# Attention keys in packed 32-row slots, scores and maxima on 32-row matmul tiles, one maximum over both key halves

## The chip, the cores and the metric
The kernel runs on one Trainium2 chip with 8 cores. Each core computes its own 512 tokens of the output (half of one of four sequences) and shares nothing with the others. The time of a run is the device time of the slowest core, in microseconds.

## What is computed
x has the shape (4, 1024, 128), all in float32:

```python
x = x + 0.5 * ffn(layernorm(x))     # 8 experts, top 2, hidden size 512, gelu
x = x + attention(layernorm(x))     # 16 heads of 8, rotary embedding, softmax, output matrix
x = x + 0.5 * ffn(layernorm(x))     # the same weights
```

The attention, for each sequence:

```python
q, k, v = (heads(x @ W + b) for W, b in ((Wq, bq), (Wk, bk), (Wv, bv)))   # (16, 1024, 8)
q, k = apply_rope(q), apply_rope(k)
attn = softmax(q @ k.T / sqrt(8))
out = (attn @ v).merge_heads() @ Wo + bo
```

## The kernel before
A core runs three phases, one behind the other: the first FFN over all 1024 tokens of its sequence in two chunks (`ffn_phase`, first=True), the attention of its 512 own queries over the 1024 keys (`attention_phase`), and the second FFN over its own 512 tokens. Each phase is a Block: its engines start together, and they wait for each other by semaphores written out by hand. What an engine does, and in what order, is the order of the lines in its function.

*Layout of queries and keys.* The 16 heads are in G = 4 groups of HG = 4. Queries and keys are split in a high and a low fp32r part, and the product of a head is high*high + low*high + high*low, so each of the 8 dimensions takes three rows; with a fourth for the maximum a head has a slot of 32 rows. The queries of a group are one tile of 128 rows (`query`), four slots below each other. The keys of a group are four planes of 128 rows and 512 columns for each half of the tokens: plane j has the keys of head j in slot j and zeros in the other rows (`own_keys`, `keys`). A matmul of plane j with the whole query tile so gives the product of head j alone. Row 3 of each dimension holds ones in the slot and meets minus the maximum in `query_max`. DVE, ACT and POOL fill planes with zeros and ones (`slot_rows`, line 254, from the constants, or `fill`, line 1254); SP places the rows by DMA (`place_keys`, line 267: three DMAs for each head and half; `place_queries`, line 260: three).

*Maxima.* Softmax takes a maximum over all keys for each query. For each group there are 4 heads x 4 query tiles x 2 key halves = 32 units: a matmul of 128 queries with 512 keys into one PSUM bank and a reduction by DVE (`neg_max_part`). `max_columns` (line 1297) joins the halves, TensorE transposes the result (`turn_max`) and `queries_with_max` adds it to the queries. The maxima of group g+1 are made beside the scores of group g.

*The end of the first FFN.* For group 0 the maxima over the own half start early: OWN_FIRST = 8 of 16 units, six of them between the last two second products (`own_maximum`, line 1022).

*The start of attention* (the list `start`, line 1120): five own maxima, the transposes of the normalised other tokens (`turn_xn`), the two key projections of the other half, the values of both halves, three own maxima, 16 maxima of the other half, and `turn_max`. `BUSY` (line 50) says how many keep-busy matmuls (128 x 128 x 512, their result unused) go before a unit: 5 before the first own maximum, 7 before `turn_xn`, 3 before the projection, 2 before own maxima 13 to 15, 3 before every fourth maximum of the other half, 1 before each other of them, 6 before `turn_max`. Two units of group 1 (EARLY) are made ahead of it.

*The loop.* For each group: 16 positions of two scores (128 keys x 512 queries, line 1525), each position with two or three maxima of the next group (`take`, `a_uses`); after every second position the four heads' sums of a key block (line 1537: an output of 32 rows for each head, fp32). ACT makes an exp of each score (line 1426), in group 3 of two at once (line 1431). The eight PSUM banks are one for the sums and a ring of seven: three for scores, four for maxima. Group 3 has no maxima beside it.

## Time and profile before
Device time: median 350.9 us of 3 runs (349.96 to 351.15). The profiled execution's slowest core (4) has a span of 348.7 us from its first to its last instruction; the others 345.1 to 348.0.

| stretch, us | what | granted clock | PE busy | DVE busy | ACT busy |
|---|---|---|---|---|---|
| 0 to 147.5 | first FFN | 0.90 | 123.2 | 127.0 | 82.4 |
| 147.5 to 185.9 | start of attention, to the first score | 0.82 | 34.5 | 26.0 | 9.6 |
| 185.9 to 262.1 | groups 0 to 2 | 1.00 | 75.7 | 65.7 | 51.2 |
| 262.1 to 282.2 | group 3 | 1.00 | 19.2 | 2.8 | 16.0 |
| 282.2 to 348.7 | end of attention, second FFN | 0.99 | 58.4 | 52.9 | 39.6 |

PE is TensorE's matmuls, PEld its weight loads, DVE VectorE, ACT ScalarE, POOL GpSimd, SP SyncE. Matmuls are pipelined, so their pitch (from start to start) says more than their duration. A clock of 1.00 is 2.4 GHz, 0.50 is 1.2 GHz.

### The profile page before, as it was taken

How to read it: one execution, taken by the hardware profiler on the slowest of the kernel's cores; microseconds unless marked ns; L12 is line 12 of the kernel's file. 1: busy time of each engine (PE TensorE's matmuls, PEld its weight loads, DVE VectorE, ACT ScalarE, POOL GpSimd, SP SyncE). 2: the span in 40 equal slices, each digit the busy share in tenths (PEclk: the TensorE clock that was granted, in tenths of full speed). 3: DMA queues.
4: the chain of work that ended last, by engine and by line, in shares of the span. 5: the costliest groups of instructions: out<-in, count | busy, mean ns of one | idle time of the engine just before them, and what ended most of it. 6: DMA issues, size and time to landing. Idle time of an engine off the chain costs nothing. (4 is left out here: it accounts for less than half of the span.)

```text
span 348.7 us, 4009 instructions; the slowest of 8 cores (345.1 to 348.7 us)
## 1 busy us (share of the span) xinstructions
PE 311.0 (89%) x1363; PEld 210.7 (60%) x1363; DVE 274.3 (79%) x410; ACT 198.7 (57%) x290; POOL 138.4 (40%) x79
## 2 busy tenths in 40 slices
PE   5878799799978986879998999999998999999974
PEld 2655578578755864646784554554543366788852
DVE  2879998948999999784398998988962066799992
ACT  1655846588565752133204766666667924988760
POOL 2735859979695854080520000100101001254450
PEclk9668889999999995896599999999999999999998
DMA  5837001011230101010221101110000000111101
GB/s 151 250 94 167 30 0 39 0 23 53 46 59 18 37 18 36 2 24 11 33 37 26 32 2 21 24 25 0 0 3 0 2 0 0 65 30 50 40 2 30
DMA packets 12712, 12.93 MB, mean 37 GB/s; under 512 B 1867, under 2 KB 8580, under 8 KB 12564
## 3 DMA queue, kind: packets, MB, share of 16 engines
q1 hardware_dynamic: 12692, 12.68, 14.7%
q8 instruction: 11, 0.18, 0.2%
q14 instruction: 9, 0.07, 0.1%
HBM read 10.02 MB, written 0.29 MB: 30 GB/s over the span
## 5 line engine op out<-in xcount | busy, mean ns | idle before, releaser
L545 POOL TENSOR_TENSOR ffn_h_lo<-ffn_h,ffn_h_hi 128x1024 fp32r<-128x1024 f32 x36 | 97.1, 2714 | 61.7 <-ACT ffn_h_hi L814 61.3
L808 ACT ACTIVATE ffn_h<-ffn_h_ps,kept_b_col 128x512 f32<-128x512 f32 x96 | 61.9, 686 | 30.8 <-PE ffn_h_ps L99 30.7
L1426 ACT ACTIVATE kept_region<-attn_ring_ps 128x512 f32<-128x512 f32 x96 | 50.5, 605 | 40.2 <-PE attn_ring_ps L1525 39.9
L99 PE MATMUL ffn_h_ps<-kept_turned,kept_w_hi 128*128 128x512 f32 x192 | 68.5, 413 | 0.0
L1292 DVE TENSOR_REDUCE kept_neg_max_part<-attn_ring_ps 128x1 f32<-128x512 f32 x96 | 59.8, 680 | 7.9 <-PE attn_ring_ps L1488 7.8
L670 DVE TENSOR_TENSOR ffn_h<-ffn_h,kept_region 128x1024 f32<-128x1024 f32 x28 | 54.9, 1997 | 6.7 <-DMA kept_region<-combine_weights 6.0
L814 ACT ACTIVATE ffn_h_hi<-ffn_h 128x1024 fp32r<-128x1024 f32 x48 | 50.9, 1059 | 11.5 <-DVE ffn_h L670 11.3
L99 PE MATMUL ffn_y_ps<-ffn_h_hi,kept_w_hi 128*128 128x512 f32 x96 | 41.0, 428 | 12.2 <-POOL ffn_h_lo L545 7.7
L99 PEld LDWEIGHTS ffn_h_ps<-kept_turned,kept_w_hi 128*128 128x128 f32 x192 | 37.9, 198 | 9.0
L99 PE MATMUL ffn_y_ps<-ffn_h_lo,kept_w_hi 128*128 128x512 f32 x96 | 40.0, 417 | 0.0
L99 PE MATMUL ffn_y_ps<-ffn_h_hi,kept_w_lo 128*128 128x512 f32 x96 | 39.9, 416 | 0.0
L99 PE MATMUL ffn_h_ps<-kept_turned,kept_w_lo 128*128 128x512 f32 x96 | 39.3, 409 | 0.0
L1274 POOL TENSOR_TENSOR attn_head_sum<-attn_head_sum,attn_den_back 128x512 f32<-128x512 f32 x3 | 3.9, 1297 | 89.1 <-DVE attn_den_back L1325 89.1
L1537 PE MATMUL attn_o_ps<-kept_region,attn_value 128*32 128x512 f32 x256 | 34.1, 604 | 0.8 <-ACT attn_head_sum L1416 0.8
L99 PEld LDWEIGHTS ffn_y_ps<-ffn_h_hi,kept_w_hi 128*128 128x128 f32 x96 | 19.4, 202 | 21.6 <-POOL ffn_h_lo L545 11.7
L1525 PE MATMUL attn_ring_ps<-attn_query_max,attn_key 128*128 128x512 f32 x80 | 32.0, 428 | 0.2
L1525 PEld LDWEIGHTS attn_ring_ps<-attn_query_max,attn_key 128*128 128x128 f32 x80 | 14.6, 188 | 20.3 <-ACT kept_region L1426 12.3
L670 DVE TENSOR_TENSOR ffn_h<-ffn_h,ffn_c_ps 128x1024 f32<-128x1024 f32 x16 | 19.0, 1216 | 6.0 <-PE ffn_c_ps L928 5.0
L1282 DVE TENSOR_REDUCE kept_neg_max_part<-attn_ring_ps 128x1 f32<-128x512 f32 x24 | 14.9, 680 | 9.6 <-PE attn_ring_ps L1472 9.6
L99 PEld LDWEIGHTS ffn_y_ps<-ffn_h_lo,kept_w_hi 128*128 128x128 f32 x96 | 19.2, 200 | 4.7
L99 PEld LDWEIGHTS ffn_y_ps<-ffn_h_hi,kept_w_lo 128*128 128x128 f32 x96 | 19.3, 201 | 4.2
L99 PEld LDWEIGHTS ffn_h_ps<-kept_turned,kept_w_lo 128*128 128x128 f32 x96 | 19.1, 198 | 4.3
(181 smaller groups left out, 449.9 us busy)
## 6 DMA issues: line engine op xcount, KB each, us to landing
kept_region<-in_W SPq DMA_DIRECT2D x16, 256.0 KB, 4.5
kept_region<-combine_weights SPq DMA_DIRECT2D x14, 256.0 KB, 3.3
kept_rope<-in_rope SPq DMA_DIRECT2D x1, 1024.0 KB
kept_x_all<-in_x SPq DMA_DIRECT2D x2, 256.0 KB, 4.5
kept_turned<-kept_high_k SPq DMA_DIRECT2D x24, 16.0 KB
attn_key<-kept_high_k SPq DMA_DIRECT2D x24, 16.0 KB
kept_region<-in_W SPq DMA_DIRECT2D x1, 320.0 KB
kept_first_query<-kept_high_q SPq DMA_DIRECT2D x4, 64.0 KB, 2.1
```

Of the source, the lines that this page charges most:

```text
L99: ins = pe.matmul(out, lhs[a], rhs[b], start=start and n == 0, stop=stop and n == len(pairs) - 1)
L545: pool.tensor_tensor(h_lo[:, i % 2, c], h[:, i % H_RING, c], h_hi[:, i % 2, c].bitcast(F32), ALU.subtract).then_inc(lo_ready, 1)
L670: dve.tensor_tensor(h[:, s, c], h[:, s, c], c_of.unsqueeze(1).to_broadcast([P, UNIT, CH]), ALU.mult).then_inc(scaled, 1)
L808: act.activation(h[:, i % H_RING, c, :], h_ps[:, c, :], ACT.Gelu_apprx_tanh, bias=kept.b1_col[:, e * HC + c:e * HC + c + 1]).then_inc(gelu ...
L814: act.activation(h_hi[:, i % 2, unit(n)], h[:, i % H_RING, unit(n)], ACT.Copy).then_inc(hi_ready, 1)
L1274: pool.tensor_tensor(head_sum[:, s % 2, :], head_sum[:, s % 2, :], den_back[:, :], ALU.mult).then_inc(head_scaled, 1)
L1282: dve.tensor_reduce(neg_max_part[:, h, q, j:j + 1], start_bank(u), AX.X, ALU.max, negate=True).then_inc(start_drained(u), 1)
L1292: dve.tensor_reduce(neg_max_part[:, h, q, j:j + 1], a_bank(n), AX.X, ALU.max, negate=True).then_inc(a_drained, 1)
L1426: act.activation(prob[:, k % 2, pair * PAIR + n, :], s_bank(g * EXPS + PAIR * p + n), ACT.Exp, scale=SCALE).then_inc(exp_done, 1)
L1525: pe.matmul(out, keys[g % len(keys)][k // QT][:, pair * PAIR + n, k % QT * P:(k % QT + 1) * P], query_max[:, g % 2, :], start=True, stop=T ...
L1537: ins = pe.matmul(o_ps[j * SLOT:(j + 1) * SLOT, :], value[:, k, g * HG + j, :], prob[:, k % 2, j, :], start=k == 0, stop=k == KT - 1)
```

## The change
- A half of a group's keys is one tile of 128 rows and 512 columns, four slots below each other as the queries are (`first_key`, `key_others`, `key_rest`), with ones where no key part lies. Three DMAs place a whole group.
- A score and a maximum of head j take the rows of slot j alone, of keys and of queries: a matmul over 32 rows.
- There are buffers for the keys and queries of all groups, so no DMA waits for a free one. GpSimd fills them: `first_key` in the first FFN, the others once the other tokens are normalised.
- From group 1 on a maximum covers both key halves: two matmuls into two neighbouring banks, one reduction over 1024 elements. 16 units for a group in place of 32. The ring of four banks is now two pairs. The head of a unit goes in the order 2, 0, 3, 1, so that it is not one of the two heads whose scores stand beside it.
- Maxima of group 0 go heads first, then query tiles. `BUSY` is as it was.

```diff
+def slot(j):
+    return slice(j * SLOT, (j + 1) * SLOT)
-def place_keys(sp, kept, out, g, j, h, done, low_waited=None):
-    rows = slice((g * HG + j) * DH, (g * HG + j + 1) * DH)
+def place_keys(sp, kept, out, g, columns, done, low_waited=None):
+    rows = slice(g * P // ROWS, (g + 1) * P // ROWS)
...
-        sp.dma_start(out[j * SLOT + r:(j + 1) * SLOT:ROWS, j, :].bitcast(F32),
-                     p[KEY][rows, part(h)].bitcast(F32)).then_inc(done, 16)
+        sp.dma_start(out[r::ROWS, :].bitcast(F32), p[KEY][rows, columns].bitcast(F32)).then_inc(done, 16)
+def own_unit(n):
+    return divmod(n, HG)
...
+                pool.memset(kept.first_key[:, :].bitcast(F32), 1.0).then_inc(kept.first_filled, 1)
...
-                        dve.tensor_copy(kept.own_keys, slot_rows(kept, OWN)).then_inc(kept.first_filled, 1)
...
-                pe.matmul(own_bank(n), kept.first_query[:, q * P:(q + 1) * P], kept.own_keys[:, j, :],
+                pe.matmul(own_bank(n), kept.first_query[slot(j), q * P:(q + 1) * P], kept.first_key[slot(j), :],
...
+        key_others = ph.sb("key_others", [P, OWN], F32R)
+        key_rest = ph.sb("key_rest", [P, G - 1, S], F32R)
...
-        UNITS = HG * QT * 2
+        UNITS = HG * QT
...
+            q, n = divmod(u, HG)
+            return (2, 0, 3, 1)[n], q
...
-        S_RING = RING // 2
-        A_RING = RING - S_RING
+        S_RING = 3
+        A_BANKS = RING - S_RING
+        A_RING = A_BANKS // 2
...
-                at_once = 3 - p % 2 if g == 0 and p < 12 else 2
+                at_once = 3 if g == 0 and p % 8 == 0 else 1
...
-            pool.memset(query[1][:, :].bitcast(F32), 0.0).then_inc(query_filled, 1)
+            pool.memset(query_more[:, :, :].bitcast(F32), 0.0).then_inc(query_filled, 1)
             att_root(pool, kept, 1)
+            pool.wait_ge(kept.xn_ready, 2 * QT)
+            pool.memset(key_others[:, :].bitcast(F32), 1.0).then_inc(others_filled, 1)
+            pool.memset(key_rest[:, :, :].bitcast(F32), 1.0).then_inc(key_filled, 1)
...
-                dve.tensor_reduce(neg_max_part[:, h, q, j:j + 1], a_bank(n), AX.X, ALU.max,
+                dve.tensor_reduce(neg_max[:, q, j:j + 1], a_banks(n), AX.XY, ALU.max,
...
-            act.activation(keys[0][1], slot_rows(kept, OWN), ACT.Copy).then_inc(others_filled, 1)
...
-            for h in range(2):
-                act.activation(keys[1][h], slot_rows(kept, OWN), ACT.Copy).then_inc(key_filled[1], 1)
...
-                pe.matmul(a_bank(n), query[t % 2][:, q * P:(q + 1) * P], keys[t % len(keys)][h][:, j, :],
-                          start=True, stop=True).then_inc(a_filled, 1)
+                if h == 0:
+                    wait(pe, a_drained, n - A_RING + 1)
...
+                ins = pe.matmul(a_banks(n)[:, h, :], query[t][slot(j), q * P:(q + 1) * P], key_half(t, h)[slot(j), :],
+                                start=True, stop=True)
...
-                pe.matmul(out, keys[g % len(keys)][k // QT][:, pair * PAIR + n, k % QT * P:(k % QT + 1) * P], query_max[:, g % 2, :],
+                j = pair * PAIR + n
+                pe.matmul(out, key_half(g, k // QT)[slot(j), k % QT * P:(k % QT + 1) * P], query_max[slot(j), g % 2, :],
                           start=True, stop=True).then_inc(s_filled, 1)
...
+                    uses = a_uses[g][p][EARLY if (g, p) == (0, 0) else 0:]
+                    beside = uses[:1] if uses and uses[0][1] < UNITS else []
                     for n in range(PAIR):
                         score(g, p, n)
-                        if (g, p) != (0, 0) or n >= EARLY:
-                            take(g, p, n)
+                        for t, u in beside:
+                            maximum(t, u, n)
```

## Rows read from the trace of the kernel before
**Rows 1.** Busy time by stretch: start of attention, groups 0 to 2, group 3.
```profile
core 4: us, PE busy (x) PEld busy (x) DVE busy (x) ACT busy (x) POOL busy (x), PEclk, DMA share, GB/s
147.50:185.90 38.40, 34.49 (x125) 24.71 (x125) 26.01 (x48) 9.55 (x7) 14.68 (x18) 0.82 0.15 26
185.90:262.10 76.20, 75.71 (x402) 40.42 (x402) 65.66 (x116) 51.19 (x98) 2.60 (x2) 1.00 0.07 14
262.10:282.20 20.10, 19.20 (x113) 7.88 (x113) 2.79 (x5) 16.01 (x17) 1.29 (x1) 1.00 0.00 1
```
**Rows 2.** The page's clock line: 40 slices of 8.7 us, in tenths.
```profile
PEclk9668889999999995896599999999999999999998
```
**Rows 3.** Timeline, TensorE, one block (start us, us, engine, line, op, tiles, count).
```profile
218.56 0.40 PE L1525 MATMUL attn_ring_ps<-attn_query_max,attn_key 128*128 128x512 f32 x1
218.80 0.40 PE L1488 MATMUL attn_ring_ps<-attn_key,kept_first_query 128*128 128x512 f32 x1
219.13 1.07 PE L1537 MATMUL attn_o_ps<-kept_region,attn_value 128*32 128x512 f32 x8
...
220.46 0.39 PE L1488 MATMUL attn_ring_ps<-kept_turned,kept_first_query 128*128 128x512 f32 x1
```
**Rows 4.** Timeline: normalising beside GpSimd's fills, the transposes' wait, the second FFN's.
```profile
150.09 1.81 POOL L1248 MEMSET attn_value<- 128x2048 f32 x1
150.18 3.87 DVE L218 TENSOR_SCALAR kept_xn<-kept_x_all,kept_att_mean_var,kept_att_rstd 128x128 f32<-128x128 f32 x4 [0.26 <-POOL kept_att_rstd L211]
...
154.10 0.66 PE L1461 MATMUL attn_ring_ps<-kept_cst,kept_xn 128*128 128x128 f32 x4 [2.36 <-DVE kept_xn L218]
...
289.60 1.12 DVE L605 TENSOR_SCALAR kept_xn<-kept_x_all,ffn_mean_var,ffn_rstd 128x128 f32<-128x128 f32 x4 [1.21 <-POOL ffn_rstd L534]
```
**Rows 5.** Timeline: the three own maxima after the values; VectorE's later reductions.
```profile
168.14 1.22 PE L251 MATMUL attn_o_ps<-kept_w_hi 128*128 128x512 f32 x2
169.16 0.63 PE L1472 MATMUL attn_ring_ps<-kept_turned,kept_first_query 128*128 128x512 f32 x1
...
170.44 0.63 PE L1472 MATMUL attn_ring_ps<-kept_turned,kept_first_query 128*128 128x512 f32 x1
...
173.58 9.06 DVE L1282 TENSOR_REDUCE kept_neg_max_part<-attn_ring_ps 128x1 f32<-128x512 f32 x15 [0.50 <-PE attn_ring_ps L1472]
```
**Rows 6.** Timeline, TensorE: the two key projections; two steps of the values.
```profile
155.45 3.56 PE L226 MATMUL attn_ring_ps<-kept_region 128*128 128x512 f32 x4
...
163.80 0.80 PE L1454 MATMUL attn_ring_ps<-kept_region 128*128 128x128 f32 x2
164.53 0.79 PE L1457 MATMUL attn_ring_ps<-kept_b_v,kept_ones_row 1*128 1x128 f32 x2
```
**Rows 7.** The reductions by line, 186 to 262 us; a VectorE instruction over 1024.
```profile
L1292 DVE TENSOR_REDUCE kept_neg_max_part<-attn_ring_ps 128x1 f32<-128x512 f32 x94 | 58.5, 680 | 7.8 <-PE attn_ring_ps L1488 7.8
...
51.13 1.22 DVE L670 TENSOR_TENSOR ffn_h<-ffn_h,ffn_c_ps 128x1024 f32<-128x1024 f32 x1 [0.79 <-PE ffn_c_ps L928]
```
**Rows 8.** Timeline, ScalarE, group 3 (one of seven alike).
```profile
274.51 1.94 ACT L1431 ACTIVATE kept_region<-attn_ring_ps 128x1024 f32<-128x1024 f32 x2 [0.18 <-PE attn_ring_ps L1525]
```
**Rows 9.** Timeline, TensorE: own maxima in the first FFN, first and next.
```profile
139.62 1.91 PE L1034 MATMUL ffn_h_ps<-kept_turned,kept_first_query 128*128 128x512 f32 x4
...
142.13 0.39 PE L99 MATMUL ffn_y_ps<-ffn_h_hi,kept_w_hi 128*128 128x512 f32 x1
```
**Rows 10.** TensorE by stretch: values of the other half, then maxima (busy, count, clock, DMA).
```profile
162.90:168.10 5.20, 5.20 (x16) 0.50 0.13 26
168.20:173.00 4.80, 4.80 (x13) 0.52 0.22 34
173.10:182.60 9.50, 9.50 (x42) 1.00 0.25 38
```
**Rows 11.** Timeline, TensorE: the last maximum of group 0, the first scores.
```profile
181.56 0.39 PE L1472 MATMUL attn_ring_ps<-attn_key,kept_first_query 128*128 128x512 f32 x1
...
185.93 0.73 PE L1525 MATMUL attn_ring_ps<-attn_query_max,kept_turned 128*128 128x512 f32 x2 [1.20 <-DVE attn_query_max L1306]
```

More of the change, by code:

```diff
@@ L1085, in attention_phase @@
         filled = ph.sem("filled")
-        key_filled = [ph.sem(f"key_filled{n}") for n in range(len(keys))]
-        key_zeroed = ph.sem("key_zeroed")
+        key_filled = ph.sem("key_filled")
         value_filled = ph.sem("value_filled")
@@ L1094, in attention_phase @@
         bo_added = ph.sem("bo_added")
-        key_placed = [ph.sem(f"key_placed{j}") for j in range(HG)]
+        key_placed = [ph.sem(f"key_placed{g}") for g in range(G)]
         max_joined = ph.sem("max_joined")
@@ L1113, in unit, with key_half @@
         def unit(u):
-            j, rest = divmod(u, 2 * QT)
-            return j, rest // 2, rest % 2
+            q, n = divmod(u, HG)
+            return (2, 0, 3, 1)[n], q
+        def key_half(t, h):
+            if t == 0:
+                return (kept.first_key, key_others)[h][:, :]
+            return key_rest[:, t - 1, part(h)]
         OWN_AFTER = OWN_FIRST + RING - 2
@@ L1252, in _ @@
             pool.memset(max_cols[:, :, :], 0.0).then_inc(filled, 1)
-            def fill(out):
-                pool.memset(out.bitcast(F32), 0.0).then_inc(key_zeroed, 1)
-            fill(keys[2][1])
-            for u in (("project", 1), ("value", 0), ("value", 1)):
-                pool.wait_ge(start_drained(u), start_count(u))
-            fill(keys[2][0])
-            pool.wait_ge(key_zeroed, 2)
-            for j in range(HG):
-                for n in range(2):
-                    pool.memset(keys[2][n][j * SLOT:(j + 1) * SLOT, j, :].bitcast(F32), 1.0).then_inc(key_filled[2], 1)
-            pool.wait_ge(key_filled[2], 2 * HG)
             x = x_all[:, part(0)].rearrange("p (t d) -> p t d", d=D)
@@ L1468, in make @@
                 elif u[0] == "max":
-                    j, q = divmod(u[2], QT)
-                    if q == 0:
-                        pe.wait_ge((own_placed, key_placed)[u[1]][j], 16 * PARTS)
-                    ins = pe.matmul(bank, query[0][:, q * P:(q + 1) * P], keys[0][u[1]][:, j, :], start=True, stop=True)
+                    q, j = own_unit(u[2])
+                    if u[1] == 1 and u[2] == 0:
+                        pe.wait_ge(key_placed[0], 16 * PARTS)
+                    ins = pe.matmul(bank, query[0][slot(j), q * P:(q + 1) * P], key_half(0, u[1])[slot(j), :], start=True, stop=True)
                 elif u[0] == "turn_max":
@@ L1556, in _ @@
             for n in range(EARLY):
-                u = [v for v in start if bank_of(v) == n % A_RING][-1]
-                pe.wait_ge(start_drained(u), start_count(u))
+                for b in range(2):
+                    u = [v for v in start if bank_of(v) == 2 * (n % A_RING) + b][-1]
+                    pe.wait_ge(start_drained(u), start_count(u))
                 take(0, 0, n)
```

108 lines of the change are left out of this document (43 added, 65 removed).

## Prediction, blind
> **What bounds the kernel now.** I read the stages first. Outside the attention phase the change touches little; inside it there are three stretches [rows 1]: the start (147.5 to 185.9 us, granted clock 0.82), the loop of the groups 0 to 2 (185.9 to 262.1, clock 1.00) and the last group (262.1 to 282.2). In the loop TensorE is busy 75.71 of 76.20 us, VectorE 65.66, ScalarE 51.19: TensorE is the bound and VectorE is close behind. The clock line of the page shows full speed from there to the end and two dips before it [rows 2].
>
> The second view is the order of time on TensorE in the loop. A key block is four scores and four maxima at a pitch of 0.24 us (218.56 to 218.80; 0.233 as a mean over eight), then eight short-named sums. From the last maximum (218.80) to the second matmul of the next block (220.46) are 1.66 us, of which two are ordinary steps; so the sums with both changes of tile shape take 1.2 us and the block 8 x 0.233 + 1.2 = 3.06 [rows 3]. The eight sums overlap: each is on 32 columns of the array, and together they take 1.07 us. 24 blocks give 73.4; with turns and outputs that is the 76.2.
>
> The third view is the start. TensorE waits 2.36 us for the normalised tokens, whose four tensor_scalars took VectorE 3.87 us while GpSimd filled `value`; the same four instructions in the second FFN took 1.12 [rows 4]. Then come the values at half clock, then three own maxima and the 16 maxima of the other half, the first three at a pitch of 1.28 us (two keep-busy matmuls and one maximum, 0.427 each), and from 173.6 on VectorE sets the pace at 9.06 / 15 = 0.604 [rows 5, 6].
>
> **The change, part by part.** It replaces the zero-padded keys (128 rows, a plane for each head) by packed ones, so that each score and each maximum contracts over 32 rows and lies on its own 32-row strip of the array. The sum is made against the profiled execution (span 348.7 us; the median of the runs, 350.9, is 2.2 above it, and I add that at the end).
>
> 1. *Loop, groups 0 to 2.* Scores of a pair lie on strips 0, 1 or 2, 3, and the maximum beside them on a third; its second half must follow its first on the same strip. If strips overlap as the column tiles of the sums do, a position (four matmuls) takes two rounds, 2 x 0.233 = 0.47 instead of 0.93, and a block 4 x 0.233 + 1.2 = 2.1 instead of 3.06. No row shows row strips side by side; the bounds are 3.06 (none) and 2.1, and I take 2.1, because the sums are the nearest row. Then TensorE is no longer late. VectorE is next: one reduction now reads two banks. One bank costs 0.604 in a row of them, and an instruction over 1024 elements lasts 1.22 us against 0.68 over 512, so 0.54 more: 1.14 [rows 5, 7]. 46 of them (48 less two done early) are 52.4 us. The other VectorE work of the stretch is 65.66 - 58.5 = 7.1 [rows 1, 7]. The last two blocks of group 2 have no maxima, and there ScalarE's eight exps set the pace, 8 x 0.53 = 4.2 (51.19 us for 96 exps and two copies [rows 1]). That is 63.7. The ring of maxima shrinks from four single banks to two pairs: a pair is filled only after the pair two back is reduced, and the sums (1.2) and the fill (0.47 and the 0.39 of the last matmul, less its overlap) stand between two reductions of 1.14 each; I allow 0.1 us for each of 22 blocks. 66 against 76.2: **-10**. Bounds: 0 and -13.
> 2. *Last group.* ScalarE pauses 0.18 us for the scores before each two exps of 1.94 [rows 8]; scores in pairs remove it: seven times 0.18, **-1**.
> 3. *Start, before the values.* GpSimd now waits for the normalised tokens before its large fills, so VectorE's four instructions should take 1.12 instead of 3.87. The transposes then start when the seven keep-busy matmuls end, 2.36 us earlier: **-2.4** (bounds 0 and -2.8). Fills of `key_others`, `key_rest` (3072 elements) and `value` follow it; the last must be done before ScalarE takes the values some 8 us later, and 8192 elements of fill at 1.8 us for 2048 [rows 4] are about 7. They run beside VectorE's rotation of the second key half and may slow it as they slowed the normalisation (2.75 us in 3.87); its result is first needed at the 16 maxima, ten microseconds on, so I count nothing. On SP's queue the keys are three DMAs for a group instead of twelve or more, behind the fills of GpSimd, with no wait for free buffers; I count nothing, as no maximum waited for them [rows 5]. ScalarE loses the fills of the padded keys and VectorE one in the first FFN, GpSimd gains a small one there: nothing, with -1 as the bound.
> 4. *End of the first FFN.* Six own maxima took 2.51 us at low clock between two products [rows 9]. On four strips: two rounds of 0.427 and two changes of shape: **-1** (bounds -1.2 and +1, if the clock rises later for it).
> 5. *The maxima of the start.* Here the change costs. The keep-busy matmuls between them stay on the whole array (19 units: three with two, four with three, twelve with one), so the shape of the tile changes twice in each unit. The nearest row is the values: there two 128-row records and two 1-row records (tile 1*128) alternate, and each pair starts 0.73 us after the last [rows 6]; the projection, the same type without such a change, takes 3.56 / 4 = 0.89 for 512 columns, so 0.44 for two records of 128. A change costs 0.29 at low clock, 0.35 for two at high clock by the sums [rows 3]. For 512-column matmuls I take 0.5 for two at low clock (bounds 0 and 0.6). The clock decides the rest. It was 0.50 through the alternation of 128-row and 1-row matmuls, and rose to 1.00 after 168.2 to 173.0, in which whole-array matmuls of 512 columns ran without a break [rows 10]. The changed kernel has no such stretch: after the values every whole-array run of one to three is broken by a 32-row matmul and two changes of shape. So I take the low level through all 19: 3 x (1.28 + 0.5) + 4 x (1.71 + 0.5) + 12 x (0.85 + 0.5) = 5.3 + 8.8 + 16.2 = 30.4 us, against the 13.4 from 168.14 to 181.56 [rows 5, 11]: +17. From there to the first score were 4.4 us [rows 11]; two early reductions now take 2.28 instead of 1.29: +1. Together **+18** (bounds +8 with no cost of the changes, +20).
>
> Sum: -10 - 1 - 2.4 - 1 + 18 = +3.6. Span 352.3, time **354.5**.
>
> *Two rules beside the rows.* The rows of the values show that each step between a 128-row and a 1-row tile costs about 0.29 us [rows 6]. The Trainium skill, page "TensorEngine Tiling (Array Packing)", Tiling Modes, Key Properties, says that a change of tiling mode drains TensorE; the trace agrees, and this rule speaks against part 5. For part 1 no row has row strips side by side. The Trainium skill, page "TensorE: Matmul & The Clock Gate", Part 3, gives 3.07 times the speed for four row tiles of 32 rows and 512 columns; by it the eight matmuls of a block would take 0.61 us (an estimate) instead of my 0.93, and VectorE would be the bound as before.
>
> **The rivals.**
> - *The clock holds or returns in the start* (the other side: faster). If a 32-row matmul keeps the clock up like a whole-array one, only the first three units are slow: 5.3 + 4 x (0.93 + 0.35) + 12 x (0.47 + 0.35) = 20.2 us, +7 instead of +17, and +8 with the early reductions. Sum -6.4, with half a microsecond more from the values if their clock is better: **344**. For it: 24 of the 40 matmuls are whole-array ones. Against it: the 1-row records of the values lay as close as that and the clock stayed low. It decides where the 19 units take less than about (13.4 + 14.4 - 1) / 19 = 1.4 us each: below that the kernel is faster.
> - *The clock stays low into the loop.* The loop has no whole-array matmul but the turns and the outputs (from group 1 on). At low level a block is 4 x 0.427 + 2 x 1.2 = 4.1 instead of 66 / 24 = 2.75: 1.35 more; through the first twelve blocks, until the first output, +16: **370**. For it: the same as for part 5, and the time is that of the slowest of eight cores. Against it: the sums use all 128 rows, and in the last group, where they are half of the work, the clock was 1.00.
> - *Strips don't overlap.* Each 32-row matmul then costs a whole step, the loop stays at 3.06 and the last group as it is; parts 3 to 5 remain: +14.6 to +4 by the clock, **361**. For it: no row shows the overlap.
>
> **How the numbers follow.** Forecast 0.35; clock held 0.33; clock low in the loop 0.20; no overlap 0.12. The predicted time is 354.5; its own range, by the bounds of parts 1 and 5, 346 to 362. For 8 in 10 the range must reach both rivals: 342 (the clock held, and changes of shape half as dear) to 370. Faster by over 0.3% (which is about what a measurement here can tell from no change): the 0.33 and a little of the forecast's lower end, 0.36; within 0.3%: 0.05; slower 0.59.
>
> **What would show it.** Part 1: 32-row matmuls starting closer than 0.1 us on different strips, blocks of 2.5 to 2.8 us, VectorE busy over nine tenths of the loop; wrong, if the pitch stays 0.23. Part 3: the transposes some 2.4 us earlier with no wait ahead. Part 5: a granted clock near 0.5 through the 16 maxima and a pitch of 1.3 us or more; wrong, if the clock is 1.00 there, or if no gap appears where the tile changes. The low-clock rival: a clock under 1.00 in the first blocks of the loop. The prediction fails most easily on the clock, since no row shows what 32-row matmuls do to it.

## The result, and the profile after
Device time 398.49 us as the median of 4 runs (393.64 to 400.44), against 350.6 us (349.96 to 351.15, 4 runs) for the kernel before: ratio 1.1326, 95% interval 1.1255 to 1.1397. In some executions of a program on all eight cores, one die shows a lower clock and a longer time; the medians in this document are over all executions, the ratios with their intervals over those without it. The prediction was 354.5 us, range 342 to 370: 44 us too low, and outside the range. The profiled execution took 393.64 us, its slowest core (1) has a span of 391.8 us, the others 383.5 to 391.6.

The busy time by stretch of core 1 of the changed kernel (start of attention, groups 0 to 2, group 3), with the columns of [rows 1]:

```profile
core 1: us, PE busy (x) PEld busy (x) DVE busy (x) ACT busy (x) POOL busy (x), PEclk, DMA share, GB/s
147.50:199.70 52.20, 50.63 (x131) 26.12 (x131) 26.14 (x49) 4.06 (x4) 11.05 (x10) 0.64 0.15 39
199.70:307.50 107.80, 103.44 (x400) 35.56 (x400) 62.25 (x65) 51.11 (x98) 2.54 (x2) 0.51 0.00 1
307.50:325.50 18.00, 14.55 (x117) 4.36 (x114) 2.81 (x6) 15.42 (x17) 1.29 (x1) 1.00 0.00 1
```

and the page's clock line, whose slices are 9.8 us each (beside [rows 2]):

```profile
PEclk9689899999999969655565555555555899999999
```

The start took 52.2 us instead of 38.4, the three groups 107.8 instead of 76.2, the last group 18.0 instead of 20.1; what follows takes 66.3 against 66.5. The sum, +13.8 + 31.6 - 2.1 - 0.2 = +43.1, is the whole difference of the spans (391.8 - 348.7). Nearly three quarters of the loss (31.6 of 43.1 us) lie in the stretch where the prediction saw the gain, and the clock is the first thing to read there: 0.51, where it was 1.00 [rows 1].

TensorE's timeline of the changed kernel: the end of the own maxima, the start, a block of group 0. Columns as in [rows 3]; L1439 is a maximum of the start, L1455 one of the loop, L1496 a score, L1508 the sums, L249 keep-busy.

```profile
140.48 0.80 PE L1029 MATMUL ffn_h_ps<-kept_first_key,kept_first_query 32*128 32x512 f32 x4
...
141.63 0.80 PE L99 MATMUL ffn_y_ps<-ffn_h_hi,kept_w_hi 128*128 128x512 f32 x1
...
162.93 1.22 PE L249 MATMUL attn_o_ps<-kept_w_hi 128*128 128x512 f32 x2
164.09 0.79 PE L1439 MATMUL attn_ring_ps<-kept_first_key,kept_first_query 32*128 32x512 f32 x1
...
165.96 0.79 PE L1439 MATMUL attn_ring_ps<-kept_first_key,kept_first_query 32*128 32x512 f32 x1
...
171.58 0.79 PE L1439 MATMUL attn_ring_ps<-attn_key_others,kept_first_query 32*128 32x512 f32 x1
...
173.03 0.79 PE L1439 MATMUL attn_ring_ps<-attn_key_others,kept_first_query 32*128 32x512 f32 x1
...
194.39 0.79 PE L1439 MATMUL attn_ring_ps<-attn_key_others,kept_first_query 32*128 32x512 f32 x1
...
199.68 0.50 PE L1496 MATMUL attn_ring_ps<-attn_query_max,kept_first_key 32*128 32x512 f32 x1 [0.84 <-DVE attn_query_max L1277]
...
220.80 0.79 PE L1496 MATMUL attn_ring_ps<-attn_query_max,attn_key_others 32*128 32x512 f32 x1
220.80 0.79 PE L1455 MATMUL attn_ring_ps<-attn_key_rest,attn_query 32*128 32x512 f32 x1
220.80 0.80 PE L1496 MATMUL attn_ring_ps<-attn_query_max,attn_key_others 32*128 32x512 f32 x2
221.39 0.63 PE L1455 MATMUL attn_ring_ps<-attn_key_rest,attn_query 32*128 32x512 f32 x2
...
223.06 1.94 PE L1508 MATMUL attn_o_ps<-kept_region,attn_value 128*32 128x512 f32 x8
224.93 0.79 PE L1496 MATMUL attn_ring_ps<-attn_query_max,attn_key_others 32*128 32x512 f32 x1
```

The strips do overlap: scores and a maximum on three strips start together at 220.80. A block nevertheless takes 224.93 - 220.80 = 4.13 us, because everything in it runs at 1.2 GHz: the eight sums take 1.94 us where they took 1.07 [rows 3]. (Only 0.31 us of the block are a wait, for ScalarE.) In the start a unit of one keep-busy matmul and one maximum has a pitch of 1.45 us (171.58 to 173.03), one of two and one 1.87 (164.09 to 165.96). Two matmuls at low clock are 0.85, so each change of tile shape costs 0.30 us at low clock.

Not every core entered the loop at low clock. On cores 0, 1, 2 and 7 it was 1.00 at the first score, behind the six keep-busy matmuls ahead of `turn_max`, and fell to 0.50 some 2 us later; on cores 3 to 6 it was 0.50 from the first score on. Core 1:

```profile
199.70:202.00 2.30, 1.85 (x11) 0.92 (x12) 1.55 (x2) 1.79 (x4) 0.00 (x0) 0.91 0.00 0
202.00:206.00 4.00, 4.00 (x19) 1.37 (x19) 3.15 (x3) 2.35 (x5) 0.00 (x0) 0.50 0.00 0
```

On cores 0 and 1, the slowest, the clock then stays at 0.50 up to 300 us, and from the first score to the first double exp are 108.4 us. On the others it comes back for part of the groups 1 and 2 (core 4: 1.00 from 260 to 270 us), and the same stretch takes 95.3 to 103.1 us.

VectorE, which the prediction took for the bound of the loop, waits for TensorE. The lines of the same stretch (199.7 to 307.5 us):

```profile
L1259 DVE TENSOR_REDUCE attn_neg_max<-attn_ring_ps 128x1 f32<-128x1024 f32 x46 | 54.8, 1221 | 35.5 <-PE attn_ring_ps L1455 35.5
L1393 ACT ACTIVATE kept_region<-attn_ring_ps 128x512 f32<-128x512 f32 x96 | 50.4, 599 | 90.4 <-PE attn_ring_ps L1496 90.2
```

46 reductions of 1.22 us are 54.8 us, less than before (58.5 [rows 7]), but VectorE idles 35.5 us before them for TensorE (7.8 before [rows 7]) and ScalarE 90 us for its scores. One line of ScalarE shows the last group, where the clock is back:

```profile
310.96 13.00 ACT L1398 ACTIVATE kept_region<-attn_ring_ps 128x1024 f32<-128x1024 f32 x14
```

Fourteen double exps without a gap, 0.93 us each; before, ScalarE paused 0.18 us after every two [rows 8].

### The profile page after: what moved, and what is told of

It reads as the page before. It is cut to its first block and busy times, and to the rows that moved or that the text cites. A ratio compares the mean times of both kernels' runs of the same rounds, so it can differ in the third digit from the quotient of the medians.

```text
span 391.8 us, 3858 instructions; the slowest of 8 cores (383.5 to 391.8 us)
## 1 busy us (share of the span) xinstructions
PE 347.1 (89%) x1363; PEld 199.2 (51%) x1363; DVE 271.4 (69%) x358; ACT 192.6 (49%) x287; POOL 135.1 (34%) x72
## 5 line engine op out<-in xcount | busy, mean ns | idle before, releaser
L1259 DVE TENSOR_REDUCE attn_neg_max<-attn_ring_ps 128x1 f32<-128x1024 f32 x48 | 57.1, 1221 | 35.6 <-PE attn_ring_ps L1455 35.5
L99 PE MATMUL ffn_h_ps<-kept_xn_t,kept_w_hi 128*128 128x512 f32 x192 | 68.8, 414 | 0.0
L1508 PE MATMUL attn_o_ps<-kept_region,attn_value 128*32 128x512 f32 x256 | 54.1, 932 | 3.5 <-ACT kept_region L1398 2.0
L1455 PE MATMUL attn_ring_ps<-attn_key_rest,attn_query 32*128 32x512 f32 x96 | 48.7, 695 | 0.9 <-DVE attn_neg_max L1259 0.9
L99 PEld LDWEIGHTS ffn_h_ps<-kept_xn_t,kept_w_hi 128*128 128x128 f32 x192 | 37.8, 197 | 9.0
L99 PE MATMUL ffn_h_ps<-kept_xn_t,kept_w_lo 128*128 128x512 f32 x96 | 39.3, 409 | 0.0
L1496 PEld LDWEIGHTS attn_ring_ps<-attn_query_max,attn_key_rest 32*128 32x128 f32 x96 | 14.0, 252 | 46.0 <-issue 25.8
L1496 PE MATMUL attn_ring_ps<-attn_query_max,attn_key_rest 32*128 32x512 f32 x96 | 34.7, 679 | 2.0 <-ACT kept_region L1393 2.0
L1249 DVE TENSOR_REDUCE kept_neg_max_part<-attn_ring_ps 128x1 f32<-128x512 f32 x24 | 16.3, 689 | 24.8 <-PE attn_ring_ps L1439 24.8
L249 PE MATMUL attn_o_ps<-kept_w_hi 128*128 128x512 f32 x51 | 26.9, 628 | 1.3 <-PEq L286 1.3
L99 PEld LDWEIGHTS ffn_h_ps<-kept_xn_t,kept_w_lo 128*128 128x128 f32 x96 | 19.0, 198 | 4.3
```

What stands on the lines that cost most here:

```text
L99: ins = pe.matmul(out, lhs[a], rhs[b], start=start and n == 0, stop=stop and n == len(pairs) - 1)
L249: pe.matmul(out, left, right, start=True, stop=True)
L1249: dve.tensor_reduce(neg_max_part[:, h, q, j:j + 1], start_bank(u), AX.X, ALU.max, negate=True).then_inc(start_drained(u), 1)
L1259: dve.tensor_reduce(neg_max[:, q, j:j + 1], a_banks(n), AX.XY, ALU.max, negate=True).then_inc(a_drained, 1)
L1455: ins = pe.matmul(a_banks(n)[:, h, :], query[t][slot(j), q * P:(q + 1) * P], key_half(t, h)[slot(j), :], start=True, stop=True)
L1496: pe.matmul(out, key_half(g, k // QT)[slot(j), k % QT * P:(k % QT + 1) * P], query_max[slot(j), g % 2, :], start=True, stop=True).then_inc ...
```

## The experiments
In all of them L-numbers are a few off those above where lines were added. Each group of runs had the kernel before beside it on the same chip: 351.2 us for runs 1 to 4, 350.4 for runs 5 to 8, 350.1 for runs 9 to 12, 349.9 for the last two. "Changed kernel" is the kernel after.

**Run 1, a longer burst ahead of the loop.** Is it only that the loop begins at low clock?

```diff
-BUSY = {..., ("turn_max",): 6}
+BUSY = {..., ("turn_max",): 16}
```

> The changed kernel with 16 instead of 6 whole-array keep-busy matmuls ahead of the last transposes of the start, so that the clock is at its upper level when the first group begins. Theory A (the loop only inherits the low clock of the start and keeps the level with which it is entered): granted clock 1.00 from 200 us on, blocks of 2.6 to 2.8 us, groups 0 to 2 in 66 to 70 us instead of 107.8, total about 355 to 362. Theory B (32-row matmuls beside the sums do not hold the clock): it falls again within the first blocks, as it did on core 1 at about 201.6 us, the groups take 105 us or more and the total is 393 to 402. Rival C (the ring of two pairs, not the clock, makes the blocks long): clock 1.00 and blocks still near 4.1 us.

394.06 us (393.45 to 396.44). The burst raised the clock on every core, and it fell again on every core 3 to 15 us behind the first score. Core 1 (windows, then TensorE's timeline):

```profile
205.00:210.00 5.00, 4.51 (x29) 1.59 (x23) 4.62 (x4) 4.03 (x8) 0.00 (x0) 1.00 0.00 0
210.00:220.00 10.00, 8.67 (x52) 3.42 (x52) 9.17 (x8) 6.41 (x12) 0.00 (x0) 0.98 0.00 0
220.00:230.00 10.00, 9.86 (x40) 3.39 (x36) 6.14 (x8) 5.23 (x10) 0.00 (x0) 0.50 0.01 2
```

```profile
208.45 1.06 PE L1508 MATMUL attn_o_ps<-kept_region,attn_value 128*32 128x512 f32 x8
...
211.11 1.06 PE L1508 MATMUL attn_o_ps<-kept_region,attn_value 128*32 128x512 f32 x8
```

A plain block at full clock takes 2.67 us (208.45 to 211.11, and the next sums start at 213.78). The prediction's loop was 66 us for 24 blocks, 2.75 each. So for a plain block that price was right, and it is the clock, not the ring of two pairs, that makes such a block 4.13 us. Not every block is plain: the next one, which has four maxima instead of two and in which TensorE waits 0.80 us for VectorE to free a pair of banks, lasts to 218.61 at full clock, 4.83 us. No core had the clock at 1.00 through the whole loop.

**Run 2, the same kernel with whole rows.** All scores and all maxima take the 128 rows of the packed tile, in the first FFN, the start, the loop and the last group; the work of every other engine stays the same. A score is then the product of four heads together, so the output is not the reference's.

```diff
-    pe.matmul(out, key_half(g, k // QT)[slot(j), ...], query_max[slot(j), ...],
+    pe.matmul(out, key_half(g, k // QT)[:, ...], query_max[:, ...],
```

> The changed kernel with every score and every maximum contracted over all 128 rows of the packed tiles: the product of four heads at once, so the output is not the reference's; buffers, DMAs, order, ring and reductions are those of the changed kernel. Theory (the height of 32 rows is what keeps the clock low): clock 1.00 from about 170 us on, no change of tile shape in the start, the maxima there at 0.60 us, blocks of 3.0 to 3.3 us, total about 346 to 352. Rival C (the ring of two pairs or the packed layout costs the time): still above 380 us.

354.72 us, ratio 1.012 (1.0001 to 1.0238). The clock is 1.00 from 190 us to the end of the loop on every core, and the start has its old pitch (one reduction each 0.605 us). One edit, the number of rows, is worth 44 of the 48 us. It leaves alone what else could have lowered the clock: the changes of tile shape in a block (two, around the sums) and the ring are the same, and TensorE starts about as many matmuls in a given time (54 records in 200 to 210 us on core 1, against 52 in run 1 from 210 to 220). What stays is the ring of two pairs: a block is 3.04 us, as before the change, but waits for the pair two back come in beside it (0.86 us at 200.15, for one). From the first score to the first double exp are 83.1 us on the slowest core (3), against 77.1 before. On cores 0, 3 and 4 the clock is 0.50 for the first blocks; the five others need 81.9.

```profile
200.15 0.74 PE L1455 MATMUL attn_ring_ps<-attn_key_rest,attn_query 128*128 128x512 f32 x2 [0.86 <-DVE attn_neg_max L1259]
...
205.22 1.06 PE L1508 MATMUL attn_o_ps<-kept_region,attn_value 128*32 128x512 f32 x8
...
208.25 1.07 PE L1508 MATMUL attn_o_ps<-kept_region,attn_value 128*32 128x512 f32 x8
```

**Run 3, no keep-busy matmuls among the maxima of the start.**

```diff
-BUSY |= {("max", 0, n): 2 for n in range(13, 16)} | {("max", 1, n): 1 if n % 4 else 3 for n in range(16)}
```

> The changed kernel without the keep-busy matmuls between the own maxima 13 to 15 and the 16 maxima of the other half (those before the first own maximum, the transposes, the projection and the last transposes stay). Theory: the stage of 19 units loses its changes of shape and its whole-array matmuls; neighbouring units lie on different strips, so VectorE sets the pace at 0.60 to 0.65 us: about 12 us instead of 30.4, first score near 181 instead of 199.7; the loop stays at the low clock. Total 373 to 381. Rival: the matmul with its low-clock pitch of 0.427 does not overlap and a weight load shows, 0.7 us or more for a unit: 380 to 385.

371.42 us, ratio 1.0596 (1.0439 to 1.0753): 27 us better than the changed kernel. VectorE now sets the pace of the maxima although the clock is 0.50: 19 reductions in 11.45 us, 0.603 each (slowest core, 6):

```profile
170.38 11.45 DVE L1248 TENSOR_REDUCE kept_neg_max_part<-attn_ring_ps 128x1 f32<-128x512 f32 x19 [5.99 <-PE attn_ring_ps L1438]
```

So the matmuls that were to hold the clock were the cost of the start, not its cure. There are 30 of them, 12.8 us at low clock (0.427 each), and their 38 changes of shape at 0.30 us are 11.4 more; the clock was 0.50 all the same. From the first keep-busy matmul of attention to the first score are 30.7 to 36.6 us instead of 51.4 to 52.3. The loop, which the edit doesn't touch, is shorter too (core 1: 101.0 us from the first score to the first double exp instead of 108.5), because the clock is back for part of it, 1.00 from 245 to 255 us on that core; why it came back there is open.

**Run 4, the wait of GpSimd alone, in the kernel before.**

```diff
             att_root(pool, kept, 1)
+            pool.wait_ge(kept.xn_ready, 2 * QT)
```

> The kernel before with one line of the change: GpSimd waits for the normalised other tokens before it fills the value tile. Theory: the four normalising instructions take 1.1 instead of 3.87 us, the transposes start some 2.4 us earlier, and with the clock as it happens to stand the total is 2 to 4.5 us below the kernel before. Rival: the value fills come too late for ScalarE, or the later stages wait for something else: no gain.

344.94 us (344.56 to 345.32), ratio 0.9841 (0.9744 to 0.9937). This is the version that beats both kernels. Timeline of its slowest core:

```profile
148.51 1.12 DVE L218 TENSOR_SCALAR kept_xn<-kept_x_all,kept_att_mean_var,kept_att_rstd 128x128 f32<-128x128 f32 x4 [0.28 <-POOL kept_att_rstd L211]
...
149.69 1.81 POOL L1249 MEMSET attn_value<- 128x2048 f32 x1 [1.21 <-DVE kept_xn L218]
149.87 0.60 PE L1462 MATMUL attn_ring_ps<-kept_cst,kept_xn 128*128 128x128 f32 x4
...
151.16 1.99 PE L226 MATMUL attn_ring_ps<-kept_region 128*128 128x512 f32 x4
```

The normalisation takes 1.12 us instead of 3.87 and the transposes wait for nothing. That is the 2.4 us of the prediction's third part. The rest comes from the clock: it is no longer lost ahead of the values, and the projection takes 1.99 instead of 3.56 us [rows 4, 6]. The kernel before shows by itself what the clock is worth here. From the first keep-busy matmul of attention to the first score, its cores 1 and 3, whose clock stays at 1.00 from 152 to 160 us, take 35.2 us, the other six 38.1 to 38.4. With the wait all eight cores take 32.6 to 34.1 us. The core shown also begins attention 1.7 us earlier (145.89 against 147.57 us), which isn't the wait's doing.

**Runs 5 and 6, which of the two holds it down.** The changed kernel with the burst of 16, and either the scores (run 5) or the loop's maxima (run 6) over all rows.

```diff
-    pe.matmul(out, key_half(g, k // QT)[slot(j), ...], query_max[slot(j), ...],        # run 5
+    pe.matmul(out, key_half(g, k // QT)[:, ...], query_max[:, ...],
-    pe.matmul(a_banks(n)[:, h, :], query[t][slot(j), ...], key_half(t, h)[slot(j), :],   # run 6
+    pe.matmul(a_banks(n)[:, h, :], query[t][:, ...], key_half(t, h)[:, :],
```

> The changed kernel with 16 instead of 6 keep-busy matmuls before the last transposes (so that the clock is at 1.00 at the first score), and with the scores of the loop and the last group over all 128 rows; the maxima stay on 32 rows. A score so adds the products of four heads: the output is not the reference's. Question: which of the 32-row matmuls lets the clock fall. Theory A (it is the share of whole-array work on TensorE that counts, whatever it is): with 4 whole-array scores in each block the clock stays at 1.00 in the groups 0 to 2; a block is then bound by TensorE: 4 x 0.23 for the scores, 4 x 2 x 0.23 for maxima halves that no longer lie beside scores of the same shape, less what overlaps, and the sums, with changes of shape between scores and maxima: 3.0 to 3.8 us. Theory B (any 32-row matmuls in between let it fall): clock 0.50 in most of the loop as with the burst alone, a block of 4.5 to 6 us because the changes of shape come on top. With A the loop takes 75 to 90 us and the time is 355 to 380; with B over 395.

> The counterpart: 16 keep-busy matmuls before the last transposes, the maxima of groups 1 to 3 in the loop over all 128 rows, the scores on 32 rows. A maximum so takes the products of four heads together, which changes only what softmax subtracts: its result can differ from the reference's by overflow and rounding. There are twice as many matmuls for the maxima as would be without the change of unit (8 of 128x512 in a block less the pairing: 4 halves in every block, as 16 units of two halves stand beside 8 blocks), so whole-array and 32-row matmuls are 4 to 4 as in the kernel with full scores. Theory A: clock 1.00 in groups 0 to 2, block 3.0 to 3.8 us, time 355 to 380. Theory B: 0.50 in most of the loop, over 395. If this one and the one with full scores differ in the clock, it isn't the count of whole-array matmuls but their order or their neighbours that decides.

471.29 and 471.71 us, the slowest of all. Whole-array and 32-row matmuls now alternate, each with a change of shape; the clock is 0.50 from 220 to 300 us on every core, and comes back only in places behind that (in run 5 core 6 has 1.00 from 310 to 320 us). The output of run 5 is not the reference's. Run 5, slowest core:

```profile
238.29 0.80 PE L1496 MATMUL attn_ring_ps<-attn_query_max,attn_key_others 128*128 128x512 f32 x1
239.01 0.79 PE L1455 MATMUL attn_ring_ps<-attn_key_rest,attn_query 32*128 32x512 f32 x1
```

```profile
247.38 1.94 PE L1508 MATMUL attn_o_ps<-kept_region,attn_value 128*32 128x512 f32 x8
255.03 1.94 PE L1508 MATMUL attn_o_ps<-kept_region,attn_value 128*32 128x512 f32 x8
```

A matmul each 0.72 us, a block of 7.65, where at most 6 were expected. With nine changes of shape in a block instead of two, these runs can't tell which kind of matmul lets the clock fall. They show only that four whole-array matmuls in a block, placed like this, don't hold it.

**Runs 7 and 8, whole-array work inside the loop.** Changed kernel without the keep-busy matmuls of run 3, with the burst of 16, and 2 (run 7) or 4 (run 8) keep-busy matmuls in each block behind the sums.

```diff
+                if g < G - 1 and pair == n == 0:
+                    busy(out, 2)
```

> The changed kernel without the keep-busy matmuls among the maxima of the start, with 16 before the last transposes, and with two whole-array keep-busy matmuls in each block of the groups 0 to 2, between the sums and the next score, in the bank that the score then overwrites. If whole-array work of about 0.45 us in each block (a sixth of it) is enough to hold the clock at 1.00, a block takes VectorE's 2.36 and what the fill adds to TensorE's own round: 2.67 us as with the burst alone at high clock, up to 3.1. From a first score at 187 to 190 us the loop then ends at 255 to 262 and the time is 341 to 352, at or below the kernel before. If it isn't enough, the clock falls as before, a block is 4.1 + 0.43 x 2 + 0.3 = 5.3 us at low clock, and the time is 385 to 410.

> The same with four keep-busy matmuls in each block. If four hold the clock: a block of 3.1 to 3.5 us, as TensorE now has 2.1 us of its own and 0.9 + 0.17 of fill, loop 75 to 84 us, time 350 to 360. If two hold it as well, this one is 4 to 10 us slower than the one with two. If two do not and four do, the line lies between, and the packed loop at full clock isn't cheaper than the loop of the kernel before (76.2 us). If four do not hold it either, block 6.1 us and over 410.

361.71 us, ratio 1.0329 (1.0289 to 1.0369), and 372.46 us (372.08 to 376.56), both outside what was expected. With two the clock is 1.00 in most of the loop on all cores, with one to three dips below (core 1 has 0.66 in 190 to 195, 0.76 in 205 to 210 and 0.83 in 250 to 260). But a block is 3.33 us on that core:

```profile
227.01 0.73 PE L248 MATMUL attn_ring_ps<-kept_w_hi 128*128 128x512 f32 x2
...
228.91 0.50 PE L1497 MATMUL attn_ring_ps<-attn_query_max,attn_key_rest 32*128 32x512 f32 x1 [0.51 <-ACT kept_region L1392]
...
230.34 0.73 PE L248 MATMUL attn_ring_ps<-kept_w_hi 128*128 128x512 f32 x2
```

The two matmuls with their changes cost 0.66 us (230.34 to the next score at 231.00), exactly what lies between 3.33 and the 2.67 of run 1. Of the gain of packing (3.06 less 2.67 us a block) nothing is left. The row at 228.91 shows that a packed block at full clock isn't bound by VectorE, as the prediction had it: TensorE waits 0.51 us for ScalarE to free the third score bank.

With four a block is 3.79 us (core 1: sums at 225.60 and 229.39); the clock is 1.00 through the whole loop on cores 1, 4 and 5, and they need 96.1 us from the first score to the first double exp.

**Runs 9 and 10, 32-row matmuls alone.** In place of the 16 whole-array matmuls of run 1's burst: 16 of 32 rows on one strip, or 64 of 32 rows on the four strips in turn, into four banks. Everything else as in run 1.

```diff
-                busy(o_ps[:, :], BUSY.get(u, 0))
+                for n in range(16):                                    # run 9
+                    pe.matmul(o_ps[:, :], kept.w_hi[slot(0), 0, 0:P], kept.w_hi[slot(0), 0, 0:OWN], start=True, stop=True)
+                for n in range(64):                                    # run 10
+                    at = slot(n % 4)
+                    pe.matmul(outs[n % 4], kept.w_hi[at, 0, 0:P], kept.w_hi[at, 0, 0:OWN], start=True, stop=True)
```

> The changed kernel with 16 keep-busy matmuls before the last transposes, as in the run with the burst, but each of them over 32 rows of one strip (tile 32*128, 512 columns) instead of the whole array: same count, same columns, same type, no change of shape between them. It asks of a 32-row matmul alone what it does to the clock. Theory C (what the chip looks at is how much of the array works): the clock stays 0.50 through them and in the loop, 16 x 0.427 = 6.8 us, then a block of 4.1 us from the start; time 396 to 406, a few us above the changed kernel. Theory D (it is the changes of tile shape and the waits between, not the rows): sixteen in a row raise the clock as sixteen whole-array ones did, the first score lies at full clock and some 5 to 15 us of the loop too; time 392 to 397 as with the whole-array burst.

> The same with 64 keep-busy matmuls over 32 rows, on the four strips in turn, into four banks. If strips overlap fully they take as long as 16 of one strip, 6.8 us at low clock, and all 128 rows work at a time. Theory C: the array is now as full as with whole-array matmuls, so the clock rises within them as it did there (16 whole-array ones raised it on every core) if the overlap is close; if the pitch of a strip's own matmuls is far above 0.427, the array is only partly filled and it stays low. Theory D: it rises as well. So: one strip low and four strips high speaks for C; both high for D; both low means that matmuls over 32 rows don't count at all, however many run side by side.

403.54 us (one run) and 399.99 us (399.8 to 400.19). Run 9, core 0, TensorE and the windows:

```profile
198.08 7.02 PE L1413 MATMUL attn_o_ps<-kept_w_hi 32*128 32x512 f32 x16
```

```profile
200.00:205.00 5.00, 5.00 (x12) 3.37 (x11) 1.69 (x2) 0.00 (x0) 0.00 (x0) 0.50 0.01 3
205.00:210.00 5.00, 3.97 (x16) 2.28 (x16) 2.50 (x3) 2.25 (x5) 0.00 (x0) 0.50 0.00 0
```

Run 10, core 0:

```profile
203.02 0.62 PE L1420 MATMUL attn_o_ps<-kept_w_hi 32*128 32x512 f32 x1
...
203.45 0.62 PE L1420 MATMUL attn_o_ps<-kept_w_hi 32*128 32x512 f32 x1
...
204.51 0.39 PE L1420 MATMUL attn_o_ps<-kept_w_hi 32*128 32x512 f32 x1
...
204.74 0.39 PE L1420 MATMUL attn_o_ps<-kept_w_hi 32*128 32x512 f32 x1
```

```profile
200.00:205.00 5.00, 5.00 (x60) 4.26 (x52) 2.02 (x2) 0.00 (x0) 0.00 (x0) 0.58 0.01 3
205.00:210.00 5.00, 3.74 (x27) 1.63 (x19) 3.17 (x4) 2.72 (x6) 0.00 (x0) 1.00 0.00 0
```

In run 10 the burst also waits until its banks are free (0.44 us). Sixteen matmuls on one strip keep TensorE busy 7 us without a gap, and the clock stays at 0.50 on all eight cores. Sixteen rounds of four strips side by side last 6 us, and the clock rises to 1.00 within or just behind them on all eight. The pitch of a round falls from 0.43 to 0.23 us at 204.5. In both TensorE is busy without a gap; what differs is how many rows of the array work at a time, and with it the number of matmuls (64 against 16). In the loop of run 10 the clock is 0.50 again by 215 us on every core.

**Runs 11 and 12, the keep-busy matmuls in TensorE's wait.** As run 7, but the two (run 11) or one (run 12) of each block go where TensorE waits for the third score bank, into the free half of the maximum's pair.

```diff
+                            if (pair, n) == (1, 0):
+                                busy(a_banks(place(t, u))[:, 1, :], 2)
```

> As the kernel with two keep-busy matmuls in each block (no keep-busy matmuls among the maxima of the start, 16 before the last transposes), but the two of each block stand where TensorE waits 0.5 us for ScalarE to free the third score bank, between the third and the fourth score, in the free half of the pair of the maximum, instead of behind the sums. There they brought a block to 3.33 us at full clock against 2.67 without. Here 0.2 + 0.23 x 2 + 0.2 us fall into a wait of 0.5, so I expect 2.8 to 3.0 us a block if the clock holds as it did with the other place, a loop 8 to 12 us shorter than there, and 349 to 354 us. If the clock doesn't hold here (two more changes of shape in a block), 385 or more.

> The same with one keep-busy matmul in each block. If one 128x512 whole-array matmul in a block holds the clock: a block of 2.7 to 2.85 us, 346 to 351 us, that is the kernel before within a per cent, and still above the kernel before with the fills of GpSimd behind the normalised tokens alone (344.9). If it doesn't hold: a block of 4.1 to 4.6 us at low clock and 375 to 395 us.

370.93 us (368.12 to 382.6) and 385.27 us (383.64 to 393.38). At full clock the block is shorter, as meant (3.05 us from sums to sums, core 3 of run 11):

```profile
232.05 1.07 PE L1507 MATMUL attn_o_ps<-kept_region,attn_value 128*32 128x512 f32 x8
...
235.10 1.06 PE L1507 MATMUL attn_o_ps<-kept_region,attn_value 128*32 128x512 f32 x8
```

But the clock holds less well. In run 11 the cores' spans go from 352.9 to 369.1 us, with stretches at 0.50 on the long ones; the device time is that of the longest. It lies between the two cases of my expectation. With one matmul a block the clock is 0.50 on all cores from 195 to 240 us, the second case of that expectation. And core 1 of run 11, one of its two shortest, still needs 86 us (183.7 to 269.8) from the first exp to the first double exp, where the kernel before needs 77; its clock was 0.50 from 200 to 205 us.

**Runs 13 and 14, the last group by itself.** Run 4's kernel with 32-row scores in group 3 only (its zero-padded planes hold the same keys in those rows), and run 4's kernel again beside it.

```diff
+                rows = slice((pair * PAIR + n) * SLOT, (pair * PAIR + n + 1) * SLOT) if g == G - 1 else slice(0, P)
-    keys[g % len(keys)][k // QT][:, ...], query_max[:, g % 2, :],
+    keys[g % len(keys)][k // QT][rows, ...], query_max[rows, g % 2, :],
```

> The kernel before with the wait of GpSimd for the normalised tokens, and with the scores of the last group alone over 32 rows: the zero-padded planes stay, but a score of head j takes only the rows of slot j, where the others hold zeros, so the result is the same. It tests the second part of the prediction by itself (about -1 us in the last group), and whether a stretch of 32-row matmuls that comes behind a loop at full clock keeps it. Mechanism 'the clock follows how much of the array works at a time': in the last group a block has four scores, two at a time, and eight sums over all rows; in the changed kernel this stretch was at 1.00. So the clock stays 1.00, a block takes 1.85 us instead of 2.12 and the time is 1.5 to 2.5 us under the run with the wait alone: 342.4 to 343.4. If the clock falls in it, the last group takes 4 us or more longer: 348 to 352.

> The kernel before with the wait of GpSimd alone, once more, as the partner of the run beside it on the same chip: 344.5 to 345.5 us.

345.33 us (7 runs, ratio 0.9843, 0.9815 to 0.9871) and 345.57 us (6 runs, ratio 0.9878, 0.9854 to 0.9901): the intervals overlap, so no gain is shown. Where the clock holds, the block is 1.84 us as expected (first rows, core 1). It doesn't hold on cores 0, 5 and 7, where it is 0.66 or 0.67 from 260 to 265 us (last row: core 7, the longest):

```profile
264.37 1.06 PE L1539 MATMUL attn_o_ps<-kept_region,attn_value 128*32 128x512 f32 x8 [0.39 <-ACT kept_region L1432]
266.21 1.06 PE L1539 MATMUL attn_o_ps<-kept_region,attn_value 128*32 128x512 f32 x8 [0.34 <-ACT kept_region L1432]
```

```profile
260.00:265.00 5.00, 3.46 (x18) 0.73 (x20) 2.10 (x4) 3.80 (x5) 1.01 (x1) 0.67 0.00 0
```

In run 14 the clock is 1.00 there on all eight. Run 13 doesn't tell whether the fewer rows or TensorE's waits for ScalarE between them cost it. Run 14 also repeats run 4.

## Why the prediction was wrong
*The step that failed* is the rival "the clock stays low into the loop", and part 1 with it: the forecast took the clock to be 1.00 in the loop, and the rival let it come back with the first output, after twelve blocks. Neither came true: part 1 was put at -10 us and measured +31.6. Low clock is not merely carried over from the start; it also sets in within the loop, since cores 0, 1, 2 and 7, and with the burst of run 1 all eight, entered it at 1.00 and lost it. The rival's price for a block was right (4.1 us; measured 4.13), its extent was not: nearly all 24 blocks on the slowest cores, not 12. With 24 it would have given 354.5 + 24 x 1.35 = 387. That makes the loop 66 + 32.4 = 98.4 us; the measured 107.8 are 9.4 more, because what lies beside the plain blocks (107.8 - 24 x 4.13 = 8.7 us; 76.2 - 73.4 = 2.8 in the kernel before) had no room in the 66. The argument that misled was "the sums use all 128 rows": they didn't suffice, and in the last group 1.00 wasn't safe either (run 13).

Point by point:
- *Part 1*, overlap of strips: right, and a plain block at full clock takes 2.67 us (run 1) against 2.75. The 66 us were too few even at full clock. An estimate from the cores of run 8 that kept it: 96.1 less 24 x (3.79 - 2.67) is 69.2 us from the first score to the first double exp, where the kernel before has 77.1, so a gain of about 8 us, not 10. The reason given, VectorE as the bound, holds less: TensorE waits for a score bank too (run 7). The price of two pairs instead of four banks was put at 0.1 us a block; in run 2 the loop is 4.8 us longer (81.9 against 77.1), 0.2 a block, with whole-row matmuls.
- *Part 2*: -1 forecast, -2.1 measured.
- *Part 3*: right in mechanism, and 2.4 us was too small: alone it takes 4.0 to 5.8 us off the start on six of the eight cores (runs 4 and 14), because the pause it removes had cost them the clock in the projection. On cores 1 and 3, which had kept the clock, the start was 35.2 us.
- *Part 4*: from the first own maximum to the next product 1.15 us instead of 2.51: -1.4 against -1.
- *Part 5*: 30.4 us forecast for the 19 units, 31.5 measured (162.93 to 194.39), change of shape 0.30 against 0.25. The first score was due at 185.9 + 14.6 = 200.5 and came at 199.68.
- *The chances*: 0.20 on low clock in the loop was too little, and the range took that rival's price for half the loop as its upper end. The values of the kernel before, where two 128-row and two 1-row matmuls alternate at 0.50 with TensorE always busy [rows 6, 10], spoke of few rows as plainly as of changes of shape. I used them for the start and not for the loop, which has 32-row matmuls in most of its rounds.

Shown: that the number of rows in the scores and maxima is the cause (run 2), that sixteen matmuls on a single strip don't raise the clock and sixteen rounds on four strips do (runs 9, 10), that the clock falls in a loop entered at 1.00 (run 1). TensorE's waits alone don't explain the fall: on core 1 of run 1 it is busy 8.67 of the 10 us around it (210 to 220 us), on core 0 of run 7 it is busy 8.64 of 10 us from 220 to 230 and the clock stays at 1.00. Open: the exact rule by which the chip decides, and why the clock comes back for part of the loop on some cores. Run 5 has more whole-array matmuls in a block than run 7 and yet stays at 0.50; the idle array at its changes of shape may be the reason, which was only argued.

The Trainium skill, page "TensorE: Matmul & The Clock Gate", Part 1, says that the clock is set by how busy TensorE has been recently. Run 9 shows that this can't be read off the busy column: 5.00 of 5.00 us busy, clock 0.50. The Trainium skill, the same page, Part 3, gives 3.07 times the speed for four row tiles of 32 rows and 512 columns. In run 10 a round of four has the pitch of a single matmul (0.43 us at low, 0.23 at full clock), so it is four times when rounds follow each other.

## What to carry to other kernels
Packing matmuls into row strips can cost more than it saves: three strips in one round and one or two in the next cost this kernel half its clock for 100 us on its slowest cores, far more than the 13% of a block that they saved. Before packing, look whether TensorE at 1.2 GHz would still be hidden, and don't mix tile shapes matmul by matmul. And keep GpSimd's large fills away from a short VectorE chain that TensorE waits for: one wait moved them and gave 1.2 to 1.6%.

## What was unexpected
- A TensorE that is busy without a gap can stay at 1.2 GHz: 16 matmuls of 32 rows, 7.0 us, clock 0.50 on eight of eight cores; 64 of them on four strips raised it on eight of eight.
- Keep-busy matmuls can make a stretch slower: without those among the maxima of the start the kernel was 27 us shorter. On core 1 the first score came at 182.5 instead of 199.7 us, since at low clock each of them takes 0.43 us and each group brings two changes of tile shape (0.30 us each).
- A pause of 2.4 us removed took 4.0 to 5.8 us off the start on six of eight cores, as the clock came with it.
- The time is that of the slowest of eight cores, and each core loses its clock at another moment: spans of 352.9 to 369.1 us in one execution of run 11, whose work is the same on all.
